# Attention and experts in one kernel: dense experts replaced by routed pages of 128 rows, sorted through HBM, with a new order of work in each page's slot

### What does this kernel compute?

```python
x = query                                            # (4, 1024, 256) float32
q, k, v = (layernorm(x) @ w + b for each of q, k, v) # 16 heads of 128
logits = q . k / sqrt(128), causal mask
attn = softmax(logits) @ v
x = x + layernorm(attn @ w_o + b_o)
h = layernorm(x)                                     # 4096 tokens
scores = softmax(h @ gate_w.T)                       # 16 experts
topk_w, topk_idx = top_k(scores, 6)
cw[token, topk_idx] = topk_w                         # 0 for the other 10 experts
for e in range(16):                                  # w_gate, w_up: 176 x 256, w_down: 256 x 176
    y = y + cw[:, e:e+1] * (silu(h @ w_gate[e].T) * (h @ w_up[e].T)) @ w_down[e].T
x = x + layernorm(y)
```

### Which lines change?

The dense expert stage is gone. In its place:

- A router (class Route) normalises the rows, computes the logits and the top 6, and gives each (token, expert) pair a slot in a table in HBM sorted by expert in pages of 128 rows. It works on 2 tiles of 128 tokens at a time (a unit, 16 in all). The units of batches 0 to 2 run inside the attention steps of the following batch; those of batch 3 run inside the first page slots of the expert stage. Each row is copied 6 times by GpSimd and sent by 12 indirect transfers in each unit.
- The expert stage walks 224 pages (192 full pages' worth of pairs, and 16 spare pages for each of two tables). In slot t it transposes the hidden rows of page t, transposes the input of page t + 3, multiplies page t - 1 by the down weights, and page t + 2 by the gate and up weights, in this order. ScalarE copies the down product ahead of the silu. TensorE reads the expert of the pages into registers every fourth slot.
- GpSimd scatters each page's product, scaled by the token's weight, to a table of 6 parts for each token. The 32 tiles of output (16 pairs) are summed from 6 parts each on VectorE; 12 pairs in slots 168 to 216, the last 4 after the last page.
- In attention, the projection of the output has the attended rows as the stationary operand and 256 columns moving (twice as many matmuls, half as wide), and it is summed in one buffer that starts from the bias.

The core of the diff follows. The old expert routine, all of it removed, is left out.

```diff
+    def pool(self, pool, p, u):
+        if p in (21, 28):
+            t = int(p == 28)
+            wait_apart(pool, self.sent, (u * 12 + 6 * t + 1) * DMA, self.passed)
+            if t == 0:
+                wait_apart(pool, self.step, (u + 1) * self.STEPS, self.passed)
+                pool.tensor_copy(self.slot[:], self.slotf[:]).then_inc(self.packed, 1)
+            pool.tensor_copy(self.copies[:, :, 0:self.D], self.rows[:, t].unsqueeze(1).to_broadcast([P, TOPK, self.D])).then_inc(self.packed, 1)
+            pool.tensor_copy(self.copies[:, :, self.D].bitcast(I32), self.dest[:, t]).then_inc(self.packed, 1)
+            pool.tensor_copy(self.copies[:, :, self.D + 1].bitcast(U32), self.idx[:, t, 0:TOPK]).then_inc(self.packed, 1)
+            pool.tensor_copy(self.copies[:, :, self.D + 2], self.top[:, t, 0:TOPK]).then_inc(self.packed, 1)
+        sends = {22: (0,), 23: (1,), 24: (2,), 25: (3,), 26: (4,), 27: (5,), 29: (6, 7), 30: (8, 9), 31: (10, 11)}.get(p, ())
+        for n in sends:
+            if n == 0:
+                wait_apart(pool, self.blank_in, 8 * DMA, self.passed)
+            if n in (0, 6):
+                wait_apart(pool, self.packed, u * 9 + 6 + 4 * (n // 6), self.passed)
+            at = bass.IndirectOffsetOnAxis(ap=self.slot[:, n // 6, n % 6:n % 6 + 1], axis=0)
+            pool.indirect_dma_start(self.xs_d, at, self.copies[:, n % 6], None).then_inc(self.sent, DMA)
+        if p == 31:
+            pool.tensor_scalar(self.dest[:], self.dest[:], float(TG * P * TOPK), 0.0, ALU.add, ALU.add).then_inc(self.moved, 1)
+            wait_apart(pool, self.moved, u + 1, self.passed)
...
+        elif p == 13:
+            wait_apart(dve, self.exp_ok, u + 1, self.passed)
+            self.done(dve, dve.tensor_reduce(self.sums[:], lg[:], AX.X, ALU.add), v + 34)
+            self.done(dve, dve.reciprocal(self.rsum[:], self.sums[:]), v + 35)
+            self.done(dve, dve.tensor_tensor(lg[:], lg[:], self.over_row(self.rsum[:]), ALU.mult), v + 36)
+            for t in range(TG):
+                last = dve.max(top[:, t], lg[:, t])
+            self.done(dve, last, v + 37)
...
+                    if at.part(s) is not None:
+                        u = at.banks(s + 1) - 1
+                        wait_apart(dve, tr_hi, at.u0 + u + 1, passed)
+                        route.evict_rest(dve, at.part(s), ps_t[:, u % 2]).then_inc(tr_lo, 1)
+                        wait_apart(dve, tr_lo, at.u0 + u + 1, passed)
+                    if at.routed:
+                        route.vector(dve, at.j * QT + s, at.unit)
...
+        def walk(eng, slots, unit, pair):
+            slots(0, 0, range(-4, 16))
+            with eng.Fori(0, units) as u:
+                for p in range(32):
+                    slots(u, 32, range(16 + p, 17 + p))
+                    unit(p, u)
+            slots(0, 0, range(144, 168))
+            slots(0, 0, range(168, 176), lambda k: pair(k, 0, "first"))
+            with eng.Fori(1, 5) as i:
+                slots(i, 8, range(168, 176), lambda k: pair(k, i, "next"))
+            slots(0, 0, range(208, 216), lambda k: pair(k, 5, "last"))
+            slots(0, 0, range(216, 218), lambda k: pair(k, 6, "over"))
+            slots(0, 0, range(218, pages + 1))
...
+            def scatter(k):
+                pool.wait_ge(y_ok, k.n + 1)
+                pool.sem_inc(passed, 1)
+                at = bass.IndirectOffsetOnAxis(ap=xs[:, k.eight, D:D + 1].bitcast(U32), axis=0)
+                pool.indirect_dma_start(y6_d, at, y[:, k.four], None).then_inc(y_out[k.four], DMA)
...
+            def slots(base, scale, span, also=None):
+                for t in span:
+                    k = Page(base, scale, t)
+                    if k.real:
+                        act.wait_ge(h_t, k.n + 1)
+                        if k.third:
+                            act.wait_ge(y_ps, k.n - 1)
+                        act.activation(hT[0][:, k.two], ps_h, ACT.Copy).then_inc(h_hi, 1)
+                    k = Page(base, scale, t + 3)
+                    if k.real:
+                        act.wait_ge(x_t, k.n + 1)
+                        if k.third:
+                            act.wait_ge(gu_ps, k.n - 1)
+                        act.activation(xT[0][:, k.two], ps_x, ACT.Copy).then_inc(x_hi, 1)
+                    if scale == 0 and t + 4 < E:
+                        weights(t + 4)
+                    k = Page(base, scale, t - 1)
+                    if k.real:
+                        act.wait_ge(y_ps, k.n + 1)
+                        if k.fifth:
+                            act.wait_ge(y_out[k.four], k.turn4 * DMA)
+                        act.activation(y[:, k.four], ps_y[:, k.two], ACT.Copy, scale=xs[:, k.eight, D + 2:D + 3]).then_inc(y_ok, 1)
+                    k = Page(base, scale, t + 2)
+                    if k.real:
+                        act.wait_ge(gu_ps, k.n + 1)
+                        if k.third:
+                            act.wait_ge(h_ok, k.n - 1)
+                        act.activation(silu[:, k.two], ps_gu[:, k.two, 0:F], ACT.Silu).then_inc(silu_ok, 1)
+                    if also:
+                        also(t % 8)
...
+            def slots(base, scale, span, also=None):
+                for t in span:
+                    k = Page(base, scale, t)
+                    if k.real:
+                        dve.wait_ge(h_hi, k.n + 1)
+                        dve.tensor_tensor(hT[1][:, k.two], ps_h, hT[0][:, k.two].bitcast(F32), ALU.subtract).then_inc(h_lo, 1)
+                    k = Page(base, scale, t + 3)
+                    if k.real:
+                        dve.wait_ge(x_hi, k.n + 1)
+                        dve.tensor_tensor(xT[1][:, k.two], ps_x, xT[0][:, k.two].bitcast(F32), ALU.subtract).then_inc(x_lo, 1)
+                    if scale == 0 and t + 4 < E:
+                        weights(t + 4)
+                    k = Page(base, scale, t + 2)
+                    if k.real:
+                        dve.wait_ge(silu_ok, k.n + 1)
+                        if k.third:
+                            dve.wait_ge(h_t, k.n - 1)
+                        dve.tensor_tensor(hid[:, k.two, 0:F], ps_gu[:, k.two, F:F2], silu[:, k.two], ALU.mult).then_inc(h_ok, 1)
+                    if scale == 0 and t == 8:
+                        owners(1, 0, early)
+                    if scale == 0 and t == early - 7:
+                        owners(2, early, pages - early)
+                    if also:
+                        also(t % 8)
...
+            def gather(g, i, z, t, late=False):
+                v = g * CV + 4 * t
+                wait_apart(dve, y6_in[t], (g + 1) * DMA, passed)
+                half = y6[:, t, 0:3].rearrange("p k d -> p (k d)")
+                step(dve.tensor_tensor(half, half, y6[:, t, 3:6].rearrange("p k d -> p (k d)"), ALU.add), v + 1)
+                if t == 0 and late:
+                    dve.wait_ge(fin, g - 1)
+                step(dve.tensor_tensor(total[z][:, t], y6[:, t, 0], y6[:, t, 1], ALU.add), v + 2)
+                step(dve.tensor_tensor(total[z][:, t], total[z][:, t], y6[:, t, 2], ALU.add), v + 3)
+                dve.bn_stats(c_stats[:, t], total[z][:, t]).then_inc(c_step, 1)
...
+            def turn_h(k):
+                pe.wait_ge(h_ok, k.n + 1)
+                if k.second:
+                    pe.wait_ge(h_lo, k.n)
+                for c in range(2):
+                    last = pe.transpose(ps_h[:, c], hid[:, k.two, c * P:(c + 1) * P], ident[:])
+                last.then_inc(h_t, 1)
+            def turn_x(k):
+                pe.wait_ge(xs_in[k.eight], k.turn8 * DMA + DMA)
+                if k.second:
+                    pe.wait_ge(x_lo, k.n)
+                for c in range(C):
+                    last = pe.transpose(ps_x[:, c], xs[:, k.eight, c * P:(c + 1) * P], ident[:])
+                last.then_inc(x_t, 1)
+            def gate_up(k, e):
+                pe.wait_ge(x_lo, k.n + 1)
+                if k.third:
+                    pe.wait_ge(h_ok, k.n - 1)
+                for p, (a, z) in enumerate(PASSES):
                     for c in range(C):
+                        last = pe.matmul(ps_gu[:, k.two, 0:F2], xT[a][:, k.two, c], wgu[z][:, bass.ds(e, 1), c].rearrange("p e f -> p (e f)"),
+                                         start=(p == 0 and c == 0), stop=(p == 2 and c == C - 1))
+                last.then_inc(gu_ps, 1)
+            def down(k, e):
+                pe.wait_ge(h_lo, k.n + 1)
+                if k.third:
+                    pe.wait_ge(y_ok, k.n - 1)
+                for p, (a, z) in enumerate(PASSES):
+                    for c in range(2):
+                        last = pe.matmul(ps_y[:, k.two], hT[a][:, k.two, c], wdn[z][:, bass.ds(e, 1), c].rearrange("p e d -> p (e d)"),
+                                         start=(p == 0 and c == 0), stop=(p == 2 and c == 1))
+                last.then_inc(y_ps, 1)
+            def owners(at):
+                _, values = nc.values_load_multi_w_load_instructions(
```

(169 more changed lines are left out.)

921 lines of the change are left out of this document (501 added, 420 removed).

### What did one profiled run look like?

The page is one execution under the profiler, slowest core; times in us unless marked ns, Lnnn a source line. Parts: engine busy times, 40 slices in busy tenths (PEclk is TensorE's granted clock), DMA queues, the critical chain, the costliest instruction groups (busy, mean ns, idle before and its releaser), DMA issues. The chain is left out here.

```text
span 2871.2 us, 52494 instructions
## 1 busy us (share of the span) xinstructions
PE 2737.8 (95%) x16110; PEld 2376.9 (83%) x16110; DVE 1866.8 (65%) x4333; ACT 1419.1 (49%) x2997; POOL 761.4 (27%) x920
## 2 busy tenths in 40 slices
PE   6999999999999999999999999995999999999998
PEld 6888988888888888989889888884788787787886
DVE  5766777666677666666767666664555555565565
ACT  4555555555555555555555555553343444343343
POOL 3333333333433323433333333334600000000000
PEclk9999999999999999999999999997999999999999
DMA  2000000100000010000000000003300000000000
GB/s 79 20 16 16 15 27 5 61 16 16 16 26 20 1 61 16 19 22 19 16 15 31 27 18 15 11 5 103 91 23 1 24 23 1 23 23 1 23 15 8
DMA packets 42195, 69.27 MB, mean 24 GB/s; under 512 B 3921, under 2 KB 19793, under 8 KB 41425
## 3 DMA queue, kind: packets, MB, share of 16 engines
q1 hardware_dynamic: 41936, 66.39, 7.3%
HBM read 57.98 MB, written 8.39 MB: 23 GB/s over the span
## 5 line engine op out<-in xcount | busy, mean ns | idle before, releaser
L296 POOL TENSOR_SCALAR prob<-prob,rtotal 128x1024 f32<-128x1024 f32 (+7 forms) x512 | 387.4, 757 | 1270.7 <-DVE rtotal L470 1270.7
L525 DVE TENSOR_TENSOR pTl<-ps_t,pTh 128x512 fp32r<-128x512 f32 (+3 forms) x768 | 407.6, 551 | 106.9 <-ACT pTh L399 90.8
L354 ACT ACTIVATE prob<-ps_s,least 128x1024 f32<-128x1024 f32 (+7 forms) x512 | 378.0, 738 | 109.8 <-DVE least L465 109.4
L465 DVE CUSTOM_DVE_ANT_0 ps_s<-ps_s,mask 128x1024 f32<-128x1024 f32 (+7 forms) x512 | 388.0, 758 | 25.8 <-PE ps_s L599 22.0
L399 ACT ACTIVATE pTh<-ps_t 128x512 fp32r<-128x512 f32 (+3 forms) x768 | 347.9, 490 | 71.4 <-PE ps_t L649 71.4
L649 PE MATMUL ps_t<-ident,prob 128*128 128x128 f32 x2304 | 346.8, 277 | 32.5 <-POOL prob L296 18.1
L611 PE MATMUL ps_w<-pTl,vh 128*128 128x256 f32 (+1 forms) x1280 | 359.3, 281 | 0.0
L611 PE MATMUL ps_w<-pTh,vh 128*128 128x256 f32 (+1 forms) x1280 | 353.4, 276 | 6.2 <-DVE pTl L525 5.9
L611 PE MATMUL ps_w<-pTh,vl 128*128 128x256 f32 (+1 forms) x1280 | 358.9, 280 | 0.0
L1039 DVE TENSOR_TENSOR hTl<-hid,hTh 128x512 fp32r<-128x512 f32 x178 | 138.2, 777 | 309.9 <-ACT hTh L917 309.9
L649 PEld LDWEIGHTS ps_t<-ident,prob 128*128 128x128 f32 x2304 | 260.0, 141 | 87.3 <-DVE pTl L525 41.6
(11 more groups left out here) (127 smaller groups left out, 5956.0 us busy)
## 6 DMA issues: line engine op xcount, KB each, us to landing
w_raw<-in_wqk SPq DMA_DIRECT2D x64, 256.0 KB, 3.2
e_raw<-in_moe SPq DMA_DIRECT2D x22, 384.0 KB, 3.1
wv_raw<-in_wv SPq DMA_DIRECT2D x32, 256.0 KB, 3.0
wo_raw<-in_wo SPq DMA_DIRECT2D x32, 256.0 KB, 2.7
attn<-projected SPq DMA_DIRECT2D x9, 512.0 KB, 4.2
res<-in_attn_query SPq DMA_DIRECT2D x9, 512.0 KB, 4.0
x<-in_attn_query SPq DMA_DIRECT2D x4, 1024.0 KB, 7.0
projected<-acc SPq DMA_DIRECT2D x4, 1024.0 KB, 4.8
```

The costliest lines, as they stand in the source:

```text
L296: pool.tensor_scalar(e, e, rtotal[:, r % 4:r % 4 + 1], 1.0, ALU.mult, ALU.mult).then_inc(prob_ok, 1)
L354: act.activation(prob[:, r % 4, 0:nb * n].rearrange("p (b n) -> p b n", b=nb), ps_s[:, r % 2, 0:nb, 0:n], ACT.Exp, bias=least[:, r % 4:r % ...
L465: dve.tensor_tensor_reduce(sc, sc, mask[:, T - nb * n:].rearrange("p (b n) -> p b n", b=nb), 1.0, HUGE, ALU.add, ALU.min, least[:, r % 4:r ...
L525: dve.tensor_tensor(lo, src, hi.bitcast(F32), ALU.subtract).then_inc(tr_lo, 1)
```

### How fast was the old version?

| what | value |
|---|---|
| median of 3 runs | 2876.33 us |
| profiled execution | 2873.22 us |
| its span, instructions | 2871.2 us, 52494 |
| PE busy | 2737.8 us (95%) |
| DVE busy | 1866.8 us (65%) |
| ACT busy | 1419.1 us (49%) |
| POOL busy | 761.4 us (27%) |
| first load of projected rows by the expert stage | issued at 1973.9 us |
| last load of projected rows by the expert stage | issued at 2674.1 us |
| last store of the attention stage | issued at 1968.3 us |

### What happened to the run time?

Run time went up by 9.1%.

The changed kernel takes 3136.78 us (median of 4 runs, 3127.0 to 3140.79), the kernel before 2874.62 us in the same session. The ratio is 1.0908, 95% interval 1.0877 to 1.0939: slower by 262 us where 175 us less were forecast. The profiled execution took 3140.73 us.

A forecast was written before the change was run, and what follows sets the result against it. TensorE was taken to set the pace of both stages. The former 2876 us plus 50 for the router in attention less 212 in the expert stage gave 2714; predicted 2700 us, 2580 to 2840 in 8 of 10 cases.

The forecast's parts named there:

- The step that failed: Attention: VectorE has 135 us of 440 free, so only bursts delay TensorE, about 4 us a unit.
- The forecast of 15 us of VectorE work a unit: Attention: each of the router's 12 units adds some 15 us of work on VectorE.
- The sends: Attention: 12 indirect sends a unit fit because GpSimd has more free time than VectorE's 135 us of 440.
- The bare page slot: Expert stage: 2.1 us of TensorE work a page, taken as 2.5 us with hand-overs and expert registers, 560 us for 224.
- The strongest rival: Expert stage: engine chain, or register reads and scatters, bind a slot at 3.7 us; kernel 2980 us; any slowdown given 0.06.
- What crowds the slots: Expert stage: router and sums of six crowd VectorE's page slots, adding 40 us.
- The tail of four pairs behind the last page: End of the expert stage: four pairs summed after the last page add 40 us.
- a forecast of 685: Whole expert stage: 560 us of pages plus 35, 10, 40 and 40 make 685 us, 212 less than before.
- The order in the slot: Page slot: with down first, its copy falls under the gate matmuls and the silu has a whole slot; no size given.
- 50 us were allowed for attention: Attention: the router's 12 units delay TensorE by about 4 us each, 50 us in all.
- 212 were hoped from the expert stage: Expert stage: 685 us in place of 897, a saving of 212 us.

### Why was the prediction wrong?

**The main cause.** The changed kernel is 262 us slower because the router, put into the attention stage, made that stage 391 us longer, and the cheaper expert stage gave back only 124. With the router's VectorE arithmetic alone left out of attention the kernel took 2861.59 us instead of 3136.78: 275 of the 391 us. With its turns on TensorE left out too it took 2782.42 us, another 79. In the three batches that carry the router TensorE waited 168 us for VectorE's low half of the transposed probabilities, where the kernel before had 10 us of such waits (us in total, times, longest us; after, then before):

```profile
PE ps_t L980 <- DVE pTl L853: 89.4, 61, 3.5
PE ps_w L943 <- DVE pTl L853: 78.5, 39, 3.3
```

```profile
PE ps_t L649 <- DVE pTl L525: 5.4, 7, 0.9
...
PE ps_w L611 <- DVE pTl L525: 4.2, 5, 1.4
```

**The step that failed: that VectorE has 135 us of 440 free in attention, so that only bursts delay TensorE, by about 4 us a unit of routing.** It was 391 / 12 = 33 us a unit. VectorE's free time in attention is for the most part not free. At each step TensorE has two banks of transposed probabilities in flight, and VectorE's subtraction empties them; VectorE works in order, so whatever stands ahead of that subtraction holds both banks. The router's arithmetic keeps VectorE busy 18 us a unit (1220.10 us in the three batches with it, 1004.52 without), and most of its 54 steps wait 0.15 us for the one before, 8 us more. These 26 us cost 23. The kernel before, given 1280 tiny dependent operations and nothing else, shows the same without a router: 402 us of them cost 295 us when spread evenly, with TensorE waiting 171 us for the same subtraction in batches 1 to 3, and 550 us in bursts of ten. An even spread would therefore, by estimate, not have saved the change either: 0.73 x 26 x 12 is 228 us, more than the 124 that the expert stage gave back.

**The size of a tiny operation.** The forecast of 15 us of VectorE work a unit, for which it named no row, was low. An operation on 128x2 values takes 161 ns and the next dependent one starts 0.31 us after it. The Trainium skill (VectorE: DVE Perf Modes, The TRN2 errata — SBUF-src ops pay a fixed extra latency per instruction) gives (N + 151) / 0.96 ns for a float32 tensor_tensor add, checked there at 512 and 2048 columns. Taken down to N = 2 that is an estimate of 159 ns; the trace agrees with its 161 ns. The inverse root is eleven such steps, twice in each unit.

**The clock, not in the forecast at all.** TensorE's granted clock fell at times from its upper level of 2.4 GHz to the lower of 1.2 GHz behind the new gaps: from 1185 to 1188 us it is 0.50, with TensorE busy throughout, right behind gaps of 2.0 and 1.7 us in which TensorE waited for VectorE (length, PE, PEld, DVE, ACT, POOL busy us, then the granted clock):

```profile
1185.00:1188.00 3.00, 3.00 (x14) 3.00 (x14) 2.19 (x8) 2.44 (x5) 0.87 (x1) 0.50 0.01 3
```

The mean over batches 1 to 3 fell from 1.00 to 0.95, and TensorE's busy time rose from 1399.60 to 1531.45 us, of which the router's own matmuls and the finer output projection are a part. With the router's arithmetic left out it was 1445.99 us for the same matmuls as in the changed kernel, at 0.98: 85 us of the 275 are the same matmuls taking longer. By an estimate from the mean clocks (0.05 x 1830 us less 0.02 x 1553 us) some 60 us are the lower clock. The Trainium skill (TensorE: Matmul & The Clock Gate, What's actually happening) describes a gate that throttles the clock unless activity releases it; the trace agrees in its direction.

**The sends.** That GpSimd's copies and 12 indirect sends a unit would cost little was right in this kernel: with them left out and all else kept it took 3142.43 us. With the router's arithmetic and turns gone, and the sends kept, TensorE still waited some 25 us more than before for probabilities that GpSimd delivers; that these are the price of the sends is not shown.

**The bare page slot was forecast well.** 2.1 us of TensorE work a page was the sum, 2.5 us were taken with hand-overs. Measured in 19 slots that have nothing else in them: 40.7 / 19 = 2.14 us. The strongest rival, a slot bound at 3.7 us by the chain of engines or by register reads and scatters, did not come in these.

**What crowds the slots was not.** 40 us were allowed for the router and the sums of six. The 128 slots that carry a router step took 375.8 us, 2.94 each, or 102 us over the quiet pace; the 48 slots with the sums took 198.1 us, 4.13 each, or 95 us over it, slower than even the rival had a slot. In the latter VectorE is busy 132.16 of 198.10 us, TensorE waits 65.5 us for VectorE's low half of the hidden rows, and the granted clock is 0.88. By these waits it is the failed step again, in a second place: VectorE's share of a slot looked free. No run left the sums out. In the slots with router steps the same wait is 42.8 us, and 17.5 us more are waits for page loads. The tail of four pairs behind the last page took 58.1 us instead of 40. By these, the expert stage is 479 us of pages (224 x 2.14), 197 of crowding, 24 of a slow start (12 until TensorE takes the first page, 12 in the first 16 slots), 10 in five slots whose pages came late, 58 of tail and some 5 of the rest: 773 us, against a forecast of 685.

**The order in the slot.** The forecast let the down product's copy fall under the gate matmuls and gave that no price. With gate and up ahead of down, and the silu ahead of the copy, the kernel took 3127.54 us, ratio 1.0881 against 1.0908 with overlapping intervals. The chosen order gained nothing here: ScalarE is busy 25.91 of 40.70 us in the quiet slots and finds its place either way.

**Sum.** 50 us were allowed for attention and it took 391; 212 were hoped from the expert stage and it gave 124. 391 - 124 is 267 us, the difference of the two profiled spans.

### What carries over to other kernels?

An engine at 65% is not free if it works in order and stands between two banks of a busier one: ask what a new operation on it stands in front of, and count with most of its length (three quarters here when spread, 1.37 times in bursts). Before such work is hidden in a tuned stage, a dose of the same length in the old kernel, some lines of dummy operations, prices it on the chip before anything else is built. Chains of tiny dependent operations (an inverse root of eleven steps on two values a partition) are the first thing to shorten, or to batch over many units.

### What did the runs show of the hardware?

- A dependent VectorE operation on 2 values a partition costs 0.31 us, half of it the operation (0.16 us) and half the wait on its own semaphore (0.15 us).
- A VectorE operation with two inputs in SBUF was held by a GpSimd operation. In the timeline of the kernel after:

```profile
621.28 0.91 POOL L621 TENSOR_SCALAR prob<-prob,rtotal 128x768 f32<-128x768 f32 x1 [4.25 <-DVE rtotal L804]
621.32 0.17 DVE L304 TENSOR_TENSOR rank<-rank,ranks 128x16 f32<-128x16 f32 x1
621.41 0.80 DVE L305 TENSOR_TENSOR count<-count,ranks 128x16 f32<-128x16 f32 x1
```

  Sixteen elements took 0.80 us and ended with GpSimd's instruction at 622.2 us; in other places the same line takes 0.16 us, and its median over 16 is 0.804. In the inverse root at 1187.48 us an operation on 128x2 values, 0.16 us elsewhere, took 0.67 us in the same way and ended with a GpSimd operation of 1.01 us. The Trainium skill (SBUF — State Buffer, SBUF: two separate sides) calls the port pair that the two engines share an exclusive lock for a whole instruction; the trace agrees.
- The gaps of these runs cost TensorE more than their own length: in the kernel before, and in it with the tiny operations spread and in bursts, the same 9164 matmuls took 1399.60, 1459.39 and 1566.33 us of busy time, at mean granted clocks of 1.00, 0.98 and 0.91.
- Expert numbers read into registers every fourth slot, and matmuls addressed through them, showed no price in the quiet slots: 2.14 us against 2.1 from the columns.
